# The first four blocks of queries in pieces of 128, 128 and 256 tokens, Wq's first half issued behind two tiles of x

## The chip, the cores and the metric

One core of a Trainium2 chip runs the kernel. The metric is the device time of one execution in microseconds (us). The engines are called PE (TensorE; PEld is its weight load), DVE (VectorE), ACT (ScalarE), POOL (GpSimd) and SP (SyncE, which here issues DMAs); a q behind a name is the engine's sequencer.

## What is computed

A gated cross-attention block and a mixture-of-experts layer, each added to x with a tanh gate. x has 2 x 512 tokens of 256 values, the context 2 x 1024, all in float32; there are 16 heads of 64.

```python
def attention(q, k, v, mask, Wq, Wk, Wv, Wo, bo):
    qh, kh, vh = heads_split(q @ Wq), heads_split(k @ Wk), heads_split(v @ Wv)
    dots = einsum('bhid,bhjd->bhij', qh, kh) * 64 ** -0.5
    dots = where(mask[:, None], -max, dots)
    out = einsum('bhij,bhjd->bhid', softmax(dots), vh)
    return heads_join(out) @ Wo + bo

x = x + tanh(g_xattn) * attention(layernorm(x), ctx, ctx, mask, Wq, Wk, Wv, Wo, bo)
x = x + tanh(g_ffn) * best_expert_of_8(layernorm(x))
```

The change touches only the start: the layernorm of the first batch of x and its product with Wq.

## The kernel before

Each engine runs an instruction stream of its own, written out in order; semaphores tie them together. P is 128, a tile is 128 tokens, QT = 4 tiles make a batch (N = 512), B = 2 batches. DC = 2 halves of the 256 values are contracted one after the other. The 1024 columns of Wq are M = 8 blocks of 128 (two heads each). A float32 matmul leaves two records in the trace, each with a weight load (PEld); a transpose leaves one.

SP issues four tiles of x (L416), Wq's first half (columns of blocks 0 to 3, L413), the mask of batch 0 (L408), Wq's second half, then mask and x of batch 1, Wk, Wv. Each tile of x has its own semaphore.

DVE runs first_variance(0), then for t = 1 to 3 first_variance(t) and first_norm(t - 1), then first_norm(3) (L1075 to L1079). first_variance(t) waits for tile t of x and computes its mean and variance (L1066, L1067). ACT takes the root (L726), and first_norm(t) waits for it and writes the normalized tile xn (L1071, L1072; in the trace xn appears as pT, whose memory it shares, and x as rows). Behind these DVE copies half of the transposed tokens from PSUM (L1082), then reduces the two masks (any_visible, L1012 to L1019) and finds from them which window of keys each batch sees (find_windows).

PE first runs nine filler matmuls on ones (keep_busy, L1522) while data is under way. xn_transposes(0, (2, 1, 0, 1)) transposes each tile as it becomes ready into banks 4 and 5 (L1534), with 2, 1, 0 and 1 fillers behind the tiles. ACT copies bank 4 to xnT (L728), DVE bank 5. Then project_q(0, m) for m = 0 to 7 multiplies Wq's block with all 512 tokens into bank m % 4 (L1606):

```python
last = nc.tensor.matmul(bank[m % 4], wq_sb[:, c, m * P:(m + 1) * P],
                        xnT[:, c, b * N:(b + 1) * N], start=(c == 0), stop=(c == DC - 1))
```

ACT or DVE copies each finished block to q_sb (L739, L1004). Within m = 4, visit_sums (L1542) adds up the masks' results, for which PE waits for DVE; find_windows follows on DVE, and SP loads the window of the context that it names. Behind m = 4 PE transposes the experts' first bias (L1885), which ACT's DMA queue has loaded (L729). ACT issues three more small loads behind it (L730 to L732); all wait in ACT's order for the copy L728. On ACT the gate (L849) needs them all.

The semaphore pro_ps counts the transposes (two for batch 0, two for batch 1), pro_act ACT's copies of them and pro_dve DVE's copy.

Of the kernel before, what the change touches and what calls it, by code (L numbers as in the profile page):

```python
# [29 lines left out]
P = 128  # L30
# [66 lines left out]
def flamingo_kernel(nc, x, ctx_in, mask, g_xattn, g_ffn, wq, wk, wv, wo, bo, wg, bg, w1, b1, w2, b2, out):  # L97
    B, N, D = x.shape
# [8 lines left out]
    DC = D // P  # L107
    IC = I // P
    QT = N // P
# [9 lines left out]
    M = INNER // P  # L119
# [16 lines left out]
    with ExitStack() as stack:  # L136
# [3 lines left out]
        def sem(name):  # L140
            return stack.enter_context(nc.semaphore(name))


        wq_sb = sb("wq_sb", [P, DC, INNER])
# [15 lines left out]
        ident = sb("ident", [P, P])  # L160
# [13 lines left out]
        xnT = sb("xnT", [P, DC, T])  # L174
# [35 lines left out]
        xn = pT[:].rearrange("p a h k n -> p (a h k n)").rearrange("p (t d) -> p t d", d=D)  # L210
# [44 lines left out]
        t_bank = stack.enter_context(nc.psum_tensor("t_bank", [P, 2, 512], F32))  # L255
        o_bank = stack.enter_context(nc.psum_tensor("o_bank", [P, 2, 512], F32))
        bank = [pair[:, i] for pair in (s_bank[0], s_bank[1], t_bank, o_bank) for i in range(2)]
# [15 lines left out]
        ln_ready = sem("ln_ready")  # L273
        dve_step = sem("dve_step")
        pro_ps = sem("pro_ps")
        pro_act = sem("pro_act")
        pro_dve = sem("pro_dve")
        visit_part = sem("visit_part")
        visit_ps = sem("visit_ps")
        visit_ready = sem("visit_ready")  # L280
# [17 lines left out]
        q_ps = sem("q_ps")  # L298
# [30 lines left out]
            return bank[2 + p % 2]  # L329

        V_ORDER = (0, 2, 3, 1)

        def xt2_bank(tt):
            return bank[4][:, (tt % 2) * D:(tt % 2 + 1) * D]
# [67 lines left out]
        def _(sp):  # L402
# [4 lines left out]
            def load_mask(b):  # L407
                sp.dma_start(mask_sb[:, b * QT:(b + 1) * QT, :],  # L408
                             mask[b].rearrange("(q p) k -> p q k", p=P)).then_inc(s_mask[b], 16)

            def load_wq(half):
                cols = slice(half * INNER // 2, (half + 1) * INNER // 2)
                sp.dma_start(wq_sb[:, :, cols], wq.rearrange("(c p) n -> p c n", p=P)[:, :, cols]).then_inc(s_wq[half], 16)  # L413

            for q in range(QT):
                sp.dma_start(x_sb[:, q, :], x[0, q * P:(q + 1) * P, :]).then_inc(s_x_tile[q], 16)  # L416
            load_wq(0)
            load_mask(0)
            load_wq(1)
            for b in range(1, B):  # L420
# [280 lines left out]
        def _(act):  # L701
# [19 lines left out]
                nc.scalar.copy(xnT[:, :, tt * P:(tt + 1) * P],  # L721
                               xt2_bank(tt).rearrange("p (c n) -> p c n", c=DC)).then_inc(xt2_sb, 1)

            for t in range(QT):
                act.wait_ge(first_var, t + 1)
                nc.scalar.activation(std[:, t:t + 1], rows[:, t, VAR:VAR + 1], ACT.Sqrt, bias=eps[:]).then_inc(first_std, 1)  # L726
            act.wait_ge(pro_ps, 1)
            nc.scalar.copy(xnT[:, 0, 0:N], bank[4]).then_inc(pro_act, 1)  # L728
            act.dma_start(b1_rows, b1).then_inc(s_b1, 16)  # L729
            act.dma_start(bo_sb[:], bo.unsqueeze(0).broadcast_to([P, D])).then_inc(s_small, 16)  # L730
            act.dma_start(bg_sb[:], bg.unsqueeze(0).broadcast_to([P, E])).then_inc(s_small, 16)
# [80 lines left out]
            def attend(S, n, slot, sums, fill, also):  # L812
# [5 lines left out]
                for u in range(AHEAD):  # L818
                    take_exp(S, g, u, sums)
                    act.wait_ge(S.v_ps, n * VU + (2 * u + 1))  # L820
                    nc.scalar.copy(*v_dst(V_ORDER[2 * u])).then_inc(S.v_act, 1)
                for u in range(PER):
# [64 lines left out]
            def rest(later_too):  # L887
# [3 lines left out]
                    take_ctxT(first, 0)  # L891
                else:
                    take_window_ctxT(0)
                act.wait_ge(pro_ps, 3)
                nc.scalar.copy(xnT[:, 0, N:T], bank[4]).then_inc(pro_act, 1)
                act.wait_ge(pro_ps, 4)
                nc.scalar.copy(xnT[:, 1, N:T], bank[5]).then_inc(pro_act, 1)
                for b in range(B):
                    if b > 0:
# [74 lines left out]
        def _(dve):  # L974
# [103 lines left out]
                first_norm(t - 1)  # L1078
            first_norm(QT - 1)  # L1079
            dve.sem_inc(var_ready, 1)  # L1080
            dve.wait_ge(pro_ps, 2)
            nc.vector.tensor_copy(xnT[:, 1, 0:N], bank[5]).then_inc(pro_dve, 1)  # L1082
            any_visible(0)
            any_visible(1)
            find_windows()
# [429 lines left out]
        def _(pe):  # L1515
# [3 lines left out]
            def keep_busy(count):  # L1519

                for _ in range(count):
                    nc.tensor.matmul(bank[0][:, 0:P], ones[:], ones[:], start=True, stop=True)  # L1522
# [3 lines left out]
            keep_busy(9)  # L1526
            pe.wait_ge(ident_ready, E + 3)

            def xn_transposes(b, between=(0,) * QT):

                for i in range(QT):
                    pe.wait_ge(ln_ready, b * QT + i + 1)
                    for c in range(DC):
                        last = nc.tensor.transpose(bank[4 + c][:, i * P:(i + 1) * P],  # L1534
                                                   xn[:, b * QT + i, c * P:(c + 1) * P], ident[:])
                        if i == QT - 1:
                            last.then_inc(pro_ps, 1)
                    keep_busy(between[i])

            def visit_sums():  # L1540
                pe.wait_ge(visit_part, B)
                nc.tensor.matmul(bank[6][0:1, 0:B * NB], ones[:, 0:1], visit_p[:].rearrange("p b c -> p (b c)"),  # L1542
                                 start=True, stop=True).then_inc(visit_ps, 1)

            xn_transposes(0, (2, 1, 0, 1))
            pe.wait_ge(s_wq[0], 16)
            pe.wait_ge(pro_act, 1)
            done = pe.alloc_register("pe_done")
            pe.reg_mov(done, 0)
            left = pe.alloc_register("pe_left")  # L1550
# [41 lines left out]
            def project_q(b, m):  # L1592
                if m >= 4:
                    pe.wait_ge(q_odd if m % 2 else q_even, b * KU + m // 2 - 1)
                elif b > 0:

                    pe.wait_ge(first.negm_ready, 4 * (b * PER - 1 + m // 2))
                if b == 0 and m == M // 2:
                    pe.wait_ge(s_wq[1], 16)
                for c in range(DC):  # L1600
                    if b == 0 and m == 4 and c == 1:
                        visit_sums()
                    if b == 0 and m == 0 and c == 1:

                        pe.wait_ge(pro_dve, 1)
                    last = nc.tensor.matmul(bank[m % 4], wq_sb[:, c, m * P:(m + 1) * P],  # L1606
                                            xnT[:, c, b * N:(b + 1) * N], start=(c == 0), stop=(c == DC - 1))
                last.then_inc(q_ps, 1)
# [25 lines left out]
            def attend_window(b, fill, also):  # L1634
# [76 lines left out]
                for u in range(1, 1 + KU):  # L1711
                    for i in range(2):
                        m = 2 * u - 2 + i
                        for c in range(DC):
                            last = nc.tensor.matmul(bank[u % 4][:, i * CK:i * CK + WK],  # L1715
                                                    wk_sb[:, c, m * P:(m + 1) * P], ctxT[:, c, 0:WK],
                                                    start=(c == 0), stop=(c == DC - 1))
                    last.then_inc(first.k_ps, 1)
                    also(f"k{u}")
                pe.wait_ge(s_wv, 16)  # L1720
                pe.wait_ge(pro_act, 3)
                pe.wait_ge(b1_ready, 1)
                if b > 0:
                    pe.wait_ge(x2_ready, b * QT)
# [28 lines left out]
            def attend(S, n, b, fill, also):  # L1753
# [56 lines left out]
                for u in range(1, 1 + KU):  # L1810
                    for i in range(2):
                        m = 2 * u - 2 + i
                        for c in range(DC):
                            last = nc.tensor.matmul(bank[u % 4][:, i * CK:(i + 1) * CK],
                                                    wk_sb[:, c, m * P:(m + 1) * P], ctxT[:, c, :],
                                                    start=(c == 0), stop=(c == DC - 1))
                    last.then_inc(S.k_ps, 1)
                    also(f"k{u}")
                pe.wait_ge(s_wv, 16)
                pe.wait_ge(pro_act, 3)  # L1820
                pe.wait_ge(b1_ready, 1)
                if b > 0:
                    pe.wait_ge(x2_ready, b * QT)
                project_v(V_ORDER[0])
                pe.wait_ge(S.k_act, n * 2 + 2)
# [51 lines left out]
                pe.wait_ge(first.pT_act, (b + 1) * (PER if later_too else M))  # L1877
                pe.wait_ge(first.pT_dve, (b + 1) * PER)

            for m in range(M):  # L1880
                project_q(0, m)
                if m == 4:
                    pe.wait_ge(s_b1, 16)
                    for ic in range(IC):
                        last = nc.tensor.transpose(bank[7][:, ic * E:(ic + 1) * E], b1_rows[:, ic * P:(ic + 1) * P],  # L1885
                                                   ident[0:E, 0:E])
                    last.then_inc(b1_ps, 1)
# [214 lines left out]
```

## Time and profile before

| | |
|---|---|
| median of 3 runs | 210.49 us (210.47 to 210.69) |
| span of the profiled execution | 216.8 us |
| PE busy | 196.8 us, 91% of the span |
| DVE busy | 125.5 us, 58% |
| ACT busy | 105.5 us, 49% |
| POOL busy | 89.5 us, 41% |

The profiled execution has no time of its own beside its span, which is longer than the median of the others. The profile has a page and views of the trace: the chain of waits goes back from the last instruction to what released each; a timeline lists an engine's instructions in order, merged where they repeat; the issues of DMAs come with the time to landing. Times in a view are from the span's start.

### The profile page before, as it was taken

To read this page: it belongs to the slowest core of one execution; us is meant where nothing else is said; L and a number is where in the kernel's file an instruction comes from. 1 tells how busy PE (TensorE), PEld (TensorE's weight loads), DVE (VectorE), ACT (ScalarE), POOL (GpSimd) and SP (SyncE) were. 2 spreads that over 40 slices of the span, in tenths; PEclk is the share of its full clock that TensorE was granted. 3 is DMA by queue.
4 is the path that set the end of the run, shared out by engine and by line. 5 is a ranking of instruction groups with operands and counts; after the bars stand their busy time and mean duration, and the time that the engine had idled before them with its cause. 6 is when DMAs were issued, how large, how long until landed. Compare 5 with 4: busy or idle time off the path is not lost.

```text
span 216.8 us, 3994 instructions
## 1 busy us (share of the span) xinstructions
PE 196.8 (91%) x1262; PEld 144.4 (67%) x1262; DVE 125.5 (58%) x526; ACT 105.5 (49%) x377; POOL 89.5 (41%) x129
## 2 busy tenths in 40 slices
PE   7899899799999999999997999989999996399940
PEld 7644576567765546888956667758889994289930
DVE  3896755998893321443279999887343450145420
ACT  3232618799994213022187999976312451135410
POOL 7000632577579600000007997689100057433460
PEclk9999999999999999999999999999999999559995
DMA  5993589999998001900000106000000014520011
GB/s 135 348 385 129 173 315 323 307 287 300 236 216 266 6 0 38 347 1 0 5 0 25 52 26 196 5 0 3 2 0 0 0 52 128 145 72 17 31 52 21
DMA packets 21505, 25.16 MB, mean 116 GB/s; under 512 B 1939, under 2 KB 19805, under 8 KB 21344
## 3 DMA queue, kind: packets, MB, share of 16 engines
q1 hardware_dynamic: 19456, 22.51, 35.2%
q0 software_dynamic: 1152, 2.12, 2.9%
q8 instruction: 13, 0.21, 0.5%
q10 hardware_dynamic: 864, 0.15, 0.4%
q14 instruction: 20, 0.16, 0.3%
HBM read 14.14 MB, written 11.68 MB: 119 GB/s over the span
## 4 chain that ended last, share of the span: by engine, by line
PE 78%; DVE 8%; ACT 5%; issue 4%; DMA 1%; POOL 1%; POOLq 0%; DVEq 0%; ACTq 0%
PE s_bank L1606 13%; PE o_bank L1561 13%; PE s_bank L1906 7%; PE o_bank L1689 7%; PE o_bank L1917 7%; PE t_bank L1663 7%; PE s_bank L1646 6%; PE s_bank L1715 4%; ACT probs L779 4%; PE o_bank L1682 4%; PE s_bank L1895 2%; PE t_bank L1697 2%; DVE probs L1249 1%; PE t_bank L1579 1%; DVE pT L1270 1%
## 5 line engine op out<-in xcount | busy, mean ns | idle before, releaser
L617 POOL TENSOR_TENSOR probs<-probs,r_col 128x512 f32<-128x512 f32 x32 | 33.4, 1043 | 62.1 <-DVE r_col L1260 61.7
L779 ACT ACTIVATE probs<-probs,negm_run 128x160 f32<-128x160 f32 x128 | 53.0, 416 | 5.1 <-DVE negm_run L1249 5.0
L1249 DVE CUSTOM_DVE_ANT_0 probs<-s_bank,maskneg 128x160 f32<-128x160 f32 x128 | 33.2, 318 | 5.8 <-PE s_bank L1646 5.6
L1606 PE MATMUL s_bank<-xnT,wq_sb 128*128 128x512 f32 x64 | 28.8, 598 | 0.5 <-ACT xnT L728 0.5
L1561 PE MATMUL o_bank<-wo_sb,oT 128*128 128x256 f32 x128 | 28.6, 379 | 0.0
L1561 PEld LDWEIGHTS o_bank<-wo_sb,oT 128*128 128x128 f32 x128 | 23.9, 190 | 3.5 <-issue 0.5
L779 ACT ACTIVATION_READ_ACCUMULATOR probs<-probs,negm_run 128x1 f32 x128 | 24.0, 187 | 0.0
L596 POOL DMA_INDIRECT out_dram<-oT x16 | 15.9, 996 | 15.8 <-DVE oT L1198 13.4
L1646 PE MATMUL s_bank<-k_sb,q_sb 64*128 64x160 f32 x256 | 22.3, 311 | 0.0
L1646 PEld LDWEIGHTS s_bank<-k_sb,q_sb 64*128 64x128 f32 x256 | 17.9, 186 | 4.8 <-issue 4.0
L1606 PEld LDWEIGHTS s_bank<-xnT,wq_sb 128*128 128x128 f32 x64 | 11.7, 190 | 13.6 <-issue 13.5
L1917 PE MATMUL o_bank<-oT,k_sb 128*128 128x256 f32 x64 | 17.6, 401 | 3.2 <-issue 3.2
L1198 DVE SCALAR_TENSOR_TENSOR oT<-o_bank,gate,oT 128x256 f32<-128x256 f32 x16 | 7.6, 482 | 22.0 <-PE o_bank L1917 17.6
L1663 PE MATMUL t_bank<-ident,probs 128*128 128x128 f32 x128 | 18.7, 284 | 1.7 <-issue 1.1
L1663 PEld LDWEIGHTS t_bank<-ident,probs 128*128 128x128 f32 x128 | 13.5, 141 | 8.7 <-issue 6.3
L1906 PE MATMUL s_bank<-k_sb,q_sb 128*128 128x128 f32 x128 | 18.8, 294 | 0.0
L581 POOL DMA_INDIRECT sorted_rows<-rows,place x8 | 8.0, 1006 | 24.0 <-DVE place L1142 22.2
L1906 PEld LDWEIGHTS s_bank<-k_sb,q_sb 128*128 128x128 f32 x128 | 17.3, 208 | 0.9 <-ACT k_sb L872 0.4
L1689 PE MATMUL o_bank<-pT,v_sb 128*64 128x256 f32 x128 | 17.5, 393 | 0.0
L881 ACT ACTIVATE k_sb<-s_bank,b1T 128x128 f32<-128x128 f32 x32 | 10.0, 364 | 14.1 <-PE s_bank L1906 9.4
L1917 PEld LDWEIGHTS o_bank<-oT,k_sb 128*128 128x128 f32 x64 | 11.4, 199 | 5.0 <-issue 3.8
L739 ACT COPY q_sb<-s_bank 128x512 f32<-128x512 f32 x10 | 5.8, 584 | 16.5 <-PE s_bank L1606 16.5
(155 smaller groups left out, 296.8 us busy)
## 6 DMA issues: line engine op xcount, KB each, us to landing
sorted_rows<-empty_row SPq DMA_DIRECT2D x8, 1040.0 KB, 14.9
oT<-in_L_ffn_W_dram SPq DMA_DIRECT2D x1, 2048.0 KB, 20.0
q_sb<-in_L_ffn_W_dram SPq DMA_DIRECT2D x1, 2048.0 KB, 8.3
oT<-sorted_rows SPq DMA_DIRECT2D x1, 1040.0 KB, 5.4
oT<-sorted_rows SPq DMA_DIRECT2D x8, 130.0 KB, 2.0
wq_sb<-in_L_xattn_Wq_dram SPq DMA_DIRECT2D x2, 512.0 KB, 6.1
mask_sb<-in_mask_BxSxS_bk_dram SPq DMA_DIRECT2D x2, 512.0 KB, 7.1
wk_sb<-in_L_xattn_Wk_dram SPq DMA_DIRECT2D x1, 1024.0 KB, 11.0
```

The costliest lines, as they stand in the source:

```text
L596: nc.gpsimd.indirect_dma_start(out=out_rows, in_=srow[g][:, p, 0:D], in_offset=None, out_offset=bass.IndirectOffsetOnAxis(ap=srow[g][:, p, ...
L617: nc.gpsimd.tensor_tensor(window_wide(u), window_wide(u), r.rearrange("p i h -> p (i h)") .unsqueeze(2).broadcast_to([P, 4, WIDE]), ALU.mu ...
L779: last = nc.scalar.activation(window_part(u, i, h), window_part(u, i, h), ACT.Exp, bias=negm_run[at], scale=-1.0, accum_out=l_run[at])
L881: last = nc.scalar.activation(hT[:, p % 2, at], hT_bank(p)[:, at], ACT.Gelu, bias=bias(ic))
L1249: nc.vector.tensor_tensor_reduce(window_part(u, i, h), s_bank[u % 2][:, h, i * CK:i * CK + WK], maskneg[:, q, 0:WK], -SCALE, LARGEST, ALU. ...
L1561: last = nc.tensor.matmul(bank[6 + tt % 2][:, 0:D], oT[:, b, m, q * P:(q + 1) * P], wo_sb[:, m, :], start=(m == 0), stop=(m == M - 1))
L1606: last = nc.tensor.matmul(bank[m % 4], wq_sb[:, c, m * P:(m + 1) * P], xnT[:, c, b * N:(b + 1) * N], start=(c == 0), stop=(c == DC - 1))
L1646: last = nc.tensor.matmul(s_bank[u % 2][:, h, i * CK:i * CK + WK], q_sb[head_rows[h], b, m, q * P:(q + 1) * P], k_sb[head_rows[h], m, 0:WK ...
L1663: last = nc.tensor.transpose(bank[4 + a][:, h * HALF + i * P:h * HALF + (i + 1) * P], window_wide(u)[:, 2 * i + h, :], ident[:])
L1689: last = nc.tensor.matmul(o_bank[head_rows[h], a, 0:HALF], v_sb[:, 0, at * DH:(at + 1) * DH], wide_pT[:, a, h, :], start=False, stop=True)
L1906: last = nc.tensor.matmul(hT_bank(e)[:, ic * P:(ic + 1) * P], w1_sb[:, e, c, ic * P:(ic + 1) * P], sxT[:, e % 2, c * P:(c + 1) * P], start ...
L1917: last = nc.tensor.matmul(bank[6 + p % 2][:, 0:D], hT[:, p % 2, ic * P:(ic + 1) * P], weights(ic), start=(ic == 0), stop=(ic == IC - 1))
```

## The change

SP issues two tiles of x, Wq's first half, then the other two tiles. PE's transposes of batch 0 go to other banks: tiles 0 and 1 to banks 6 and 7, tiles 2 and 3 to banks 4 and 5. Blocks 0 to 3 are computed in three pieces (FIRST_CUTS): tokens of tile 0, of tile 1, of tiles 2 and 3, each piece for all four blocks, into parts of banks 0 to 3. PE's order is now: transposes of tiles 0 and 1, wait for Wq's half, first piece, transposes of tiles 2 and 3, second piece, third piece, and blocks 4 to 7 as before. ACT takes the roots of tiles 0 and 1, copies tile 0 and tile 1, takes the roots of tiles 2 and 3 and copies both of these at once. DVE has no copy any more; its order is otherwise as it was. The fillers between the transposes are gone; the nine at the start stay. The counts of pro_ps and pro_act are lowered to fit.

```diff
@@ sync
-            for q in range(QT):
+            def load_x_tile(q):
                 sp.dma_start(x_sb[:, q, :], x[0, q * P:(q + 1) * P, :]).then_inc(s_x_tile[q], 16)
+
+            for q in range(2):
+                load_x_tile(q)
             load_wq(0)
+            for q in range(2, QT):
+                load_x_tile(q)
             load_mask(0)
             load_wq(1)
@@ scalar
-            for t in range(QT):
+            def first_root(t):
                 act.wait_ge(first_var, t + 1)
                 nc.scalar.activation(std[:, t:t + 1], rows[:, t, VAR:VAR + 1], ACT.Sqrt, bias=eps[:]).then_inc(first_std, 1)
-            act.wait_ge(pro_ps, 1)
-            nc.scalar.copy(xnT[:, 0, 0:N], bank[4]).then_inc(pro_act, 1)
+
+            def first_xT(k):
+
+                a, z = FIRST_CUTS[k], FIRST_CUTS[k + 1]
+                act.wait_ge(first_xt_ps, z)
+                src = t_bank[:, :, 0:(z - a) * P] if k == 2 else bank[6 + k][:, 0:DC * P].rearrange("p (c n) -> p c n", c=DC)
+                nc.scalar.copy(xnT[:, :, a * P:z * P], src).then_inc(first_xt_sb, 1)
+
+            for t in range(2):
+                first_root(t)
+            for k in range(2):
+                first_xT(k)
+            for t in range(2, QT):
+                first_root(t)
+            first_xT(2)
             act.dma_start(b1_rows, b1).then_inc(s_b1, 16)
@@ vector
-            dve.wait_ge(pro_ps, 2)
-            nc.vector.tensor_copy(xnT[:, 1, 0:N], bank[5]).then_inc(pro_dve, 1)
             any_visible(0)
@@ tensor
+            def first_transposes(tiles):
+
+                for i in tiles:
+                    pe.wait_ge(ln_ready, i + 1)
+                    for c in range(DC):
+                        dst = bank[6 + i][:, c * P:(c + 1) * P] if i < 2 else bank[4 + c][:, (i - 2) * P:(i - 1) * P]
+                        last = nc.tensor.transpose(dst, xn[:, i, c * P:(c + 1) * P], ident[:])
+                    last.then_inc(first_xt_ps, 1)
+
+            def first_queries(k):
+
+                at = slice(FIRST_CUTS[k] * P, FIRST_CUTS[k + 1] * P)
+                pe.wait_ge(first_xt_sb, k + 1)
+                for m in range(M // 2):
+                    for c in range(DC):
+                        last = nc.tensor.matmul(bank[m][:, at], wq_sb[:, c, m * P:(m + 1) * P], xnT[:, c, at],
+                                                start=(c == 0), stop=(c == DC - 1))
+                    if FIRST_CUTS[k + 1] == QT:
+                        last.then_inc(q_ps, 1)
+
...
-            xn_transposes(0, (2, 1, 0, 1))
+            first_transposes((0, 1))
             pe.wait_ge(s_wq[0], 16)
-            pe.wait_ge(pro_act, 1)
+            first_queries(0)
+            first_transposes((2, 3))
+            first_queries(1)
+            first_queries(2)
...
-                    if b == 0 and m == 0 and c == 1:
-
-                        pe.wait_ge(pro_dve, 1)
...
-            for m in range(M):
+            for m in range(M // 2, M):
                 project_q(0, m)
```

## Rows read from the trace of the kernel before

**Rows 1.** The page: the chain by engine and line; weight loads of L1606.

```profile
PE 78%; DVE 8%; ACT 5%; issue 4%; DMA 1%; POOL 1%; POOLq 0%; DVEq 0%; ACTq 0%
PE s_bank L1606 13%; PE o_bank L1561 13%; PE s_bank L1906 7%; PE o_bank L1689 7%; PE o_bank L1917 7%; PE t_bank L1663 7%; PE s_bank L1646 6%; PE s_bank L1715 4%; ACT probs L779 4%; PE o_bank L1682 4%; PE s_bank L1895 2%; PE t_bank L1697 2%;
...
L1606 PEld LDWEIGHTS s_bank<-xnT,wq_sb 128*128 128x128 f32 x64 | 11.7, 190 | 13.6 <-issue 13.5
```

**Rows 2.** The chain in order of time: start us, us, what.

```profile
9.28 7.96 PE s_bank L1606 x18
17.24 0.20 PE o_bank L1542 x2
...
24.07 0.87 PE t_bank L1534 x8
```

**Rows 3.** Timeline of SP: start us, us, what was issued.

```profile
0.79 1.81 SPq L416 DMA_DIRECT2D rows<-in_x_dram  x4
2.63 0.43 SPq L413 DMA_DIRECT2D wq_sb<-in_L_xattn_Wq_dram  x1
```

**Rows 4.** Issues alone in a stretch, each: KB, us from issue to landing.

```profile
rows<-in_x_dram SPq DMA_DIRECT2D x1, 128.0 KB, 3.1
wq_sb<-in_L_xattn_Wq_dram SPq DMA_DIRECT2D x1, 512.0 KB, 5.0
mask_sb<-in_mask_BxSxS_bk_dram SPq DMA_DIRECT2D x1, 512.0 KB, 6.2
```

**Rows 5.** Timeline of DVE, columns as above and idle time with its releaser.

```profile
5.33 0.42 DVE L1066 BATCH_NORM_STATS2 stats<-rows 128x6 f32<-128x256 f32 x1
...
6.05 0.41 DVE L1072 TENSOR_SCALAR pT<-rows 128x256 f32<-128x256 f32 x1
...
7.62 0.41 DVE L1072 TENSOR_SCALAR pT<-rows 128x256 f32<-128x256 f32 x1
...
9.35 2.35 DVE L1012 TENSOR_REDUCE rowmin<-mask_sb 128x64 f32<-128x1024 uint16 x2
```

**Rows 6.** Timeline of ACT: root of tile 3, copy of the transposed tokens.

```profile
7.05 0.29 ACT L726 ACTIVATE std<-rows,eps 128x1 f32<-128x1 f32 x1 [0.75 <-DVE rows L1067]
8.46 0.58 ACT L728 COPY xnT<-t_bank 128x512 f32<-128x512 f32 x1 [1.11 <-PE t_bank L1534]
```

**Rows 7.** Timeline of PE: fillers, tile 0's transposes, fillers.

```profile
1.21 3.92 PEld L1522 LDWEIGHTS s_bank<-ones 128*128 128x128 f32 x18 [1.21 <-POOL first_w L538]
...
5.57 0.66 PE L1534 MATMUL t_bank<-ident,pT 128*128 128x128 f32 x2
...
7.09 0.31 PEld L1522 LDWEIGHTS s_bank<-ones 128*128 128x128 f32 x2
```

**Rows 8.** Late PE: timeline; chain; windows (PE, PEld, DVE, ACT, POOL busy, clock, DMA).

```profile
193.22 1.74 PEld L1906 LDWEIGHTS s_bank<-k_sb,q_sb 128*128 128x128 f32 x8
195.97 0.97 PEld L1906 LDWEIGHTS s_bank<-k_sb,q_sb 128*128 128x128 f32 x8
...
162.98 3.46 PE o_bank L1561 x16
182.30 3.18 issue
189.99 1.11 PE s_bank L1895 x4
...
194.00:194.80 0.80, 0.80 (x6) 0.80 (x5) 0.00 (x0) 0.14 (x1) 0.00 (x0) 0.50 0.00 0
194.80:196.00 1.20, 1.20 (x9) 1.05 (x9) 0.00 (x0) 0.62 (x2) 0.00 (x0) 0.99 0.00 0
```

**Rows 9.** Timeline of DVE: the last of its mask work.

```profile
16.31 0.19 DVE L1019 TENSOR_TENSOR visit_p<-fullb,blockmin 128x32 f32<-128x32 f32 x1
```

**Rows 10.** Issues of ACT's queue: KB, us from issue to landing.

```profile
bo_sb<-in_L_xattn_bo_dram ACTq DMA_DIRECT2D x1, 128.0 KB, 6.9
wg_sb<-in_L_ffn_Wg_dram ACTq DMA_DIRECT2D x1, 8.0 KB, 9.4
```

More of the change, by code:

```diff
@@ L276, in flamingo_kernel @@
         pro_act = sem("pro_act")
-        pro_dve = sem("pro_dve")
+        first_xt_ps = sem("first_xt_ps")
+        first_xt_sb = sem("first_xt_sb")
         visit_part = sem("visit_part")
@@ L331, in flamingo_kernel @@
         V_ORDER = (0, 2, 3, 1)
+        FIRST_CUTS = (0, 1, 2, QT)
         def xt2_bank(tt):
@@ L893, in rest @@
                     take_window_ctxT(0)
-                act.wait_ge(pro_ps, 3)
+                act.wait_ge(pro_ps, 1)
                 nc.scalar.copy(xnT[:, 0, N:T], bank[4]).then_inc(pro_act, 1)
-                act.wait_ge(pro_ps, 4)
+                act.wait_ge(pro_ps, 2)
                 nc.scalar.copy(xnT[:, 1, N:T], bank[5]).then_inc(pro_act, 1)
@@ L1527, in _, with xn_transposes @@
             pe.wait_ge(ident_ready, E + 3)
-            def xn_transposes(b, between=(0,) * QT):
+            def first_transposes(tiles):
[14 more added lines that the diff above has]
+                        last.then_inc(q_ps, 1)
+            def xn_transposes(b):
                 for i in range(QT):
@@ L1537, in xn_transposes @@
                             last.then_inc(pro_ps, 1)
-                    keep_busy(between[i])
             def visit_sums():
@@ L1720, in attend_window @@
                 pe.wait_ge(s_wv, 16)
-                pe.wait_ge(pro_act, 3)
+                pe.wait_ge(pro_act, 2)
                 pe.wait_ge(b1_ready, 1)
@@ L1819, in attend @@
                 pe.wait_ge(s_wv, 16)
-                pe.wait_ge(pro_act, 3)
+                pe.wait_ge(pro_act, 2)
                 pe.wait_ge(b1_ready, 1)
```

## Prediction

> **What bounds the kernel now.** I read the chain of waits first. PE holds 78% of it, and the query projection (L1606) is its largest line [rows 1]. In order of time [rows 2], PE's chain begins in earnest at 9.28 us with 18 projection records in 7.96 us (0.43 us each at 512 columns). It goes on at 17.24 with the visit sum (L1542), then the other projection records, and at 24.07 the next transposes. Between 9.28 and 24.9 PE hardly stands still, so what the change does to the end of the first four blocks reaches the end of the kernel one for one. Ahead of 9.28 the chain alternates between DVE and DMA. So the stage to work out is 0 to 17 us, on five queues: SP's issues, the landings, DVE, ACT, PE.
>
> SP issues four tiles of x from 0.79, 0.45 us apart, then Wq's first half at 2.63 [rows 3]. The tiles land 3.1 us or less after issue (the last, issued at 2.15, at about 5.25), Wq's half 5.0 after (7.65), the first mask, issued at 3.1, at 9.3 [rows 4]: in the order of issue. DVE does statistics of tile t+1 before the normalization of tile t: statistics of tile 2 at 5.33, normalization of tile 1 at 6.05 to 6.46, the last one at 7.62 to 8.03 [rows 5]. ACT's roots need 0.29 us each, its 512-column copy 0.58 [rows 6]. On PE [rows 7] the 18 filler records from 1.21 take 3.92 us of weight loads, 0.218 each; from 7.09 on two take 0.31 (0.155 each).
>
> **Pieces themselves.** The first four blocks are 16 records of 512 columns (16 x 0.43 = 6.88 us). They become 16 + 16 records of 128 and 16 of 256 columns. No row has L1606 at 128 columns; the nearest, L1906 with its own weight load per record, takes 0.97 us for 8 (0.121), and L1561 at 256 columns 3.46 for 16 (0.216) [rows 8]. The sum at the full clock is 1.94 + 1.94 + 3.46 = 7.34, 0.46 more than now. If each record cost its whole 0.19 us weight load [rows 1] it would be 3.04 + 3.04 + 3.46 = 9.54, 2.7 more. I take 0.121, the spacing of a stream of the same shape; it can't be below 0.43/4 = 0.108 (7.96/18 at 512 columns, by the columns), which would be 0.4 less in all.
>
> **The issue order.** Wq's half is issued at 1.70, tiles 2 and 3 at 2.15 and 2.6; masks and all behind keep their times. Wq's half took 2.4 us from the last tile's landing to its own (5.25 to 7.65). Put behind tile 1 (landing 4.2) it lands at 6.6, and tile 2, one 128 KB tile later (0.45), at 7.1, tile 3 at 7.5. Bounds for tile 2: 5.2 (its old 3.0 us from issue) and 7.65 (as if nothing were gained from the earlier start). I take 7.1, as the landings stand in the order of issue in [rows 4].
>
> [...]
>
> **DVE.** Its order is not changed: statistics of tile 2 stand ahead of the normalization of tile 1. So tile 1, landed at 4.2 (its issue at 1.24 plus 3), waits for tile 2. From statistics of tile 2 to the end of normalization 1 are 1.13 us (5.33 to 6.46 [rows 5]): it ends at 7.1 + 1.13 = 8.25 instead of 6.46. PE has both transposes ahead of the first queries, so it starts these only behind it: weight load 0.1 later, two transposes 0.43 at the half clock (below), first query record at 8.8. Wq's half (6.6) and the copy of tile 0 are long there. Hence the first piece starts 0.5 us earlier than now (9.28), not 2 us.
>
> **ACT.** Root 2 now stands behind the copy of tile 1. That copy needs tile 1's transposes (0.1 to the weight load and 0.66 for two, as tile 0's [rows 7]): 9.05; copy 0.58 at most (that of 512 columns), root 0.29, reciprocal and normalization 0.7 (ACT's root end 7.34 to 8.03 [rows 5, 6]): normalization 2 ends at 10.6, 3 at about 11.2. PE is in the first piece until then, so it waits for neither.
>
> **The clock.** The page prints a granted clock of 1.0 for the start, but the records' spacing says otherwise. Late in the kernel, records of 128 columns are 1.74/8 = 0.218 us apart where the granted clock is 0.50 (1.2 GHz), and 0.97/8 = 0.121 where it is 1.00 (2.4 GHz) [rows 8]. The fillers at the start stand at 0.218, so they run at the 1.2 GHz level until about 7.1, 5.9 us after the first record, with PE kept busy nearly throughout. In the tail the level is 0.50 behind a wait of 3.18 us (from 182.30 on), and rises at 194.8, 4.8 us after dense work began again at 189.99 [rows 8]. The change removes the fillers between the transposes. Then PE works from 1.21 to about 6.0, stands for 2.3 us until 8.35, and starts again. I take it that the level is still 1.2 GHz there, and that it rises as in these two places, 4.8 to 5.9 us after work began: at 13.2 to 14.2, taken as 13.7 (an estimate from two cases). First piece 16 x 0.218 = 3.49: 8.8 to 12.3. Four transposes 0.87: 13.15. Second piece: 2.5 records to 13.7, 13.5 x 0.121 = 1.63: 15.35. Third piece 3.46: 18.8. Now the four blocks end at 17.24 - 2 x 0.43 = 16.4 by the chain [rows 2]. The shift is +2.4 us.
>
> **Copies and waits that go.** DVE loses its copy. It starts on the mask at 11.2 instead of 9.35 [rows 5], needs 7.15 us to its last visit row (9.35 to 16.50 [rows 9]), so 18.35; PE comes to the visit sum at 18.8 + 0.86 = 19.65, covered by 1.3 us. ACT's four small issues (L729 to L732) stand behind its last copy, which moves from 8.46 [rows 6] to about 13.2; bo needs 6.9 us to land, wg 9.4 [rows 10]. b1, first of them, shows no landing; by bo's it would be there at 20.1. PE wants it after m = 4, a second behind the visit sum: 17.24 + 1.1 + 2.4 = 20.7 (cover 0.6; were it gone, up to 2.5 by wg's time). wg would land at about 24, when ACT gets to the gate behind the statistics of the second batch, itself late by 2.4. Cost 0.
>
> **The tail.** A shift moves its work against the clock's fall and rise. If the rise keeps its distance from the restart at 189.99, nothing is added. Up to 194.8 the level is half; a dense stretch more or fewer at the half level is worth up to 1 us either way (8 records, 1.74 against 0.97 [rows 8]). I take 0.
>
> **Sum.** +2.4 us. The profiled execution has a span of 216.8 us and no other time; it is 6.3 above the median of 210.49, and the stretch here is absolute time, so I add it to the median: 212.9 us. Scaled by the ratio of the two it would be 212.8.
>
> **Rivals.** (1) The clock is at its full level when the first piece starts, since 4.8 us of work lay ahead and the hole is only 2.3 (the wait in the tail was 3.18). Then the first piece runs from 8.6 to 10.5, normalization 3 ends at 10.5 to 10.9 (the transposes end sooner), second piece 11.0 to 12.9, third to 16.4: no loss on PE, but DVE is late next: mask work from 10.7 ends at 17.85, so the visit sum is at 17.95 instead of 17.24: +0.7, 211.2 us. Against it: the spacing above. Chance 0.22.
> (2) The other side: tile 2 is not held up. If it lands at 5.2, normalization 1 ends at 6.5 as now, the first piece starts at 7.1 at the full clock, normalization 3 ends at 8.9, third piece ends at 15.3, 1 us earlier. The gain is capped by DVE, whose mask lands at 9.3 and whose rows are there at 16.5 at the earliest, so the visit sum is at 16.6 instead of 17.24: -0.6, 209.9 us. It decides from a landing of tile 2 before about 6.2 (6.2 + 3.6 from its landing to the last normalization + 7.15 + 0.1 = 17.05) and needs the full clock; at the half clock the same landing gives about +0.6. Chance of a visible gain 0.12; of a time between, no visible change, 0.13.
> (3) As forecast but with tile 2 at 7.65 and the rise at 14.2 or later, or the tail against it: +3.0 to +3.5, 213.5 to 214.0. It is the upper part of my own case; the two together 0.50. Anything else, above 214: 0.03.
>
> **Numbers.** Under 0.2% (0.42 us) a measurement of this kernel can't tell a difference from none. Faster 0.12, same 0.13, slower 0.75. The likeliest case alone reaches from 211.7 to 214.0; with rival 1 and half of the no-change cases, 210.5 to 214.0.
>
> **What would show it.** The trace after should have: statistics of tile 2 at about 7.1 with DVE idle ahead of it; first query record at 8.8, thus no earlier than 8.5; its 128-column records 0.218 apart, and 0.12 from 13 to 14 us on; the end of the third piece at 18.8; the visit sum waiting for PE and not for DVE. The forecast is wrong if tile 2 lands before 6.2, or if the first piece's records stand at 0.11 to 0.14.

## The result

The changed kernel takes 211.89 us (median of 7 runs, 211.26 to 213.38) against 210.47 us (210.14 to 210.73) before: a ratio of 1.0068, 95% interval 1.0043 to 1.0094, thus 0.9 to 2.0 us slower. The forecast was slower with a chance of 0.75, and 212.9 us.

The profiled execution after took 211.92 us with a span of 210.2. The span before was 216.8, so the two spans say the opposite of the times; a second profile of the kernel before (below, c1) settled that: the long tail belonged to that one execution. I therefore compare the first 160 us with either profile of before and the tail with c1 alone.

The chain of waits after, in order of time (start us, us, what):

```profile
2.16 5.32 DMA rows<-in_x_dram
...
7.51 0.44 DVE stats L1086
...
8.24 0.42 DVE pT L1092
...
8.70 0.69 PE o_bank L1553 x2
9.39 2.90 PE s_bank L1562 x16
12.29 0.44 PE t_bank L1553 x4
12.73 5.24 PE s_bank L1562 x32
17.97 0.86 PE s_bank L1643 x2
18.83 0.20 PE o_bank L1579 x2
...
25.65 0.87 PE t_bank L1572 x8
```

The chain begins with the DMA of tile 2, issued at 2.16 and landed 5.3 us later, where a tile took 3.1 before [rows 4]. Wq's half, issued just ahead of it at 1.69, took 5.4 us and landed at about 7.1 (forecast 6.6). Behind tile 2's landing come its statistics, the normalization of tile 1, the transposes of tile 1 and only then the first piece (L1562, 16 records). The visit sum is at 18.83, 17.24 before [rows 2], and the transposes of the second batch at 25.65 instead of 24.07: +1.59 and +1.58 us. The shift stays: the output projection of batch 1 starts at 152.51, 150.93 before.

DVE after (start us, us, idle time with its releaser in brackets) against [rows 5]:

```profile
4.96 0.43 DVE L1086 BATCH_NORM_STATS2 stats<-rows 128x6 f32<-128x256 f32 x1 [0.67 <-DMA rows<-in_x_dram]
...
7.51 0.43 DVE L1086 BATCH_NORM_STATS2 stats<-rows 128x6 f32<-128x256 f32 x1 [1.41 <-DMA rows<-in_x_dram]
...
8.24 0.41 DVE L1092 TENSOR_SCALAR pT<-rows 128x256 f32<-128x256 f32 x1
...
10.03 0.16 DVE L1091 RECIPROCAL rows<-std 128x1 f32<-128x1 f32 x1 [0.82 <-ACT std L733]
...
11.07 2.33 DVE L1032 TENSOR_REDUCE rowmin<-mask_sb 128x64 f32<-128x1024 uint16 x2
...
18.04 0.19 DVE L1039 TENSOR_TENSOR visit_p<-fullb,blockmin 128x32 f32<-128x32 f32 x1
```

DVE waits 1.41 us for tile 2, while tile 1 (statistics at 4.96) lies ready to be normalized. Later it waits 0.82 us for ACT, whose root of tile 2 stands behind its copy of tile 1. It gets to the mask at 11.07 instead of 9.35.

PE after: weight loads, and windows (PE, PEld, DVE, ACT, POOL busy, then the granted clock and the DMA share):

```profile
1.21 3.78 PEld L1540 LDWEIGHTS s_bank<-ones 128*128 128x128 f32 x18 [1.21 <-POOL first_w L545]
...
8.70 0.29 PEld L1553 LDWEIGHTS o_bank<-ident,pT 128*128 128x128 f32 x2 [2.29 <-DVE pT L1092]
8.97 3.13 PEld L1562 LDWEIGHTS s_bank<-xnT,wq_sb 128*128 128x128 f32 x16
...
5.00:8.00 3.00, 0.59 (x4) 0.20 (x2) 1.49 (x6) 0.67 (x2) 0.00 (x0) 1.00 1.06 380
8.07:11.40 3.33, 2.70 (x13) 2.70 (x14) 2.36 (x10) 0.75 (x3) 0.00 (x0) 0.52 1.07 364
11.60:14.00 2.40, 2.40 (x23) 2.40 (x23) 2.33 (x5) 0.59 (x1) 0.00 (x0) 1.00 1.08 393
```

The weight loads stop for 2.29 us ahead of tile 1's transposes (the matmul records for 2.05). In 5 to 8 us PE works 0.59 us of 3, and from 8.2 to 11.6 the granted clock is at its half level, 0.50: just when the first piece runs. That piece needs 3.1 us; where the views print 1.00 and the records stand 0.11 to 0.12 apart, the same 16 take 1.95 us (e4) and 2.02 (e5 below).

### The profile page after: what moved, and what is told of

It is laid out like the page before. It is cut to its first block, busy times and chain, and to the rows that moved or that the text cites. A ratio compares the mean times of both kernels' runs of the same rounds, so it can differ in the third digit from the quotient of the medians.

```text
span 210.2 us, 4043 instructions
## 1 busy us (share of the span) xinstructions
PE 192.6 (92%) x1286; PEld 144.8 (69%) x1286; DVE 125.2 (60%) x525; ACT 106.1 (50%) x379; POOL 89.7 (43%) x129
## 4 chain that ended last, share of the span: by engine, by line
PE 79%; DVE 6%; ACT 5%; DMA 3%; issue 2%; POOL 1%; SPq 1%; POOLq 0%; DVEq 0%; ACTq 0%
PE o_bank L1601 13%; PE s_bank L1643 10%; PE o_bank L1726 7%; PE t_bank L1700 7%; PE s_bank L1943 7%; PE s_bank L1683 6%; PE o_bank L1954 6%; PE s_bank L1752 4%; ACT probs L799 4%; PE s_bank L1562 4%; PE o_bank L1719 4%; DMA rows<-in_x_dram 3%; PE s_bank L1932 2%; PE t_bank L1734 2%; DVE probs L1267 1%
## 5 line engine op out<-in xcount | busy, mean ns | idle before, releaser
L1643 PE MATMUL s_bank<-xnT,wq_sb 128*128 128x512 f32 x48 | 21.9, 599 | 0.0
L1943 PE MATMUL s_bank<-k_sb,q_sb 128*128 128x128 f32 x128 | 17.2, 277 | 0.1
L1954 PE MATMUL o_bank<-oT,k_sb 128*128 128x256 f32 x64 | 16.4, 383 | 0.0
L1943 PEld LDWEIGHTS s_bank<-k_sb,q_sb 128*128 128x128 f32 x128 | 15.7, 192 | 0.9 <-issue 0.4
L1643 PEld LDWEIGHTS s_bank<-xnT,wq_sb 128*128 128x128 f32 x48 | 8.7, 190 | 9.2 <-issue 9.0
L1192 DVE SCALAR_TENSOR_TENSOR rows<-o_bank,gate,rows 128x256 f32<-128x256 f32 x8 | 3.9, 483 | 16.7 <-PE o_bank L1601 16.7
L1726 PEld LDWEIGHTS o_bank<-pT,v_sb 128*64 128x64 f32 x128 | 7.6, 136 | 7.9 <-issue 5.3
```

The source lines that it names most:

```text
L1726: last = nc.tensor.matmul(o_bank[head_rows[h], a, 0:HALF], v_sb[:, 0, at * DH:(at + 1) * DH], wide_pT[:, a, h, :], start=False, stop=True)
L1943: last = nc.tensor.matmul(hT_bank(e)[:, ic * P:(ic + 1) * P], w1_sb[:, e, c, ic * P:(ic + 1) * P], sxT[:, e % 2, c * P:(c + 1) * P], start ...
L1954: last = nc.tensor.matmul(bank[6 + p % 2][:, 0:D], hT[:, p % 2, ic * P:(ic + 1) * P], weights(ic), start=(ic == 0), stop=(ic == IC - 1))
```

## The experiments

Theory A: the loss comes from tile 2. It lands behind Wq's half, DVE has its statistics ahead of tile 1's normalization, and PE's first piece waits for tile 1. Theory B: the half clock in the first piece, left without fillers, adds to it. Rivals: the smaller records themselves; the issue order alone. The column before has the kernel before, timed beside each run on the same chip. Times are medians; the ratio and its interval are estimated from the single runs, so the ratio can differ from that of the two medians by up to 0.2% (e4: 1.0071 against 1.0054). The changed kernel itself was timed once, 1.4 us above its before (210.47); the other runs are best compared with it by their distance from their own.

| run | edit | us | before | ratio, 95% interval |
|---|---|---|---|---|
| e1 | changed kernel, old issue order | 211.42 | 210.61 | 1.0033 [1.0010, 1.0057] |
| e2 | before, new issue order | 214.35 | 210.61 | 1.0181 [1.0151, 1.0212] |
| e3 | changed, DVE's order turned | 210.18 | 210.61 | 0.9976 [0.9960, 0.9993] |
| e4 | changed, six fillers in the gap | 211.74 | 210.61 | 1.0071 [1.0042, 1.0099] |
| e5 | e3 and two more fillers | 209.48 | 210.64 | 0.9954 [0.9938, 0.9970] |
| e6 | e1 and four fillers | 210.91 | 210.64 | 1.0013 [0.9996, 1.0030] |
| e7 | before without its fillers between | 213.13 | 210.64 | 1.0105 [1.0080, 1.0130] |
| e8 | e5, visit sum in m = 5 | 210.48 | 210.64 | 1.0006 [0.9982, 1.0030] |
| e9 | e1 and six fillers | 211.32 | 210.68 | 1.0033 [1.0017, 1.0049] |
| e10 | before with more fillers | 210.67 | 210.68 | 1.0000 [0.9987, 1.0012] |
| e11 | e5, old issue order | 210.96 | 210.63 | 1.0018 [1.0001, 1.0035] |
| c1 | before, second profile | 210.71 | 210.68 | one run |

**e1, the old issue order in the changed kernel.**

```diff
-            for q in range(2):
+            for q in range(QT):
                 load_x_tile(q)
             load_wq(0)
-            for q in range(2, QT):
-                load_x_tile(q)
```

> The changed kernel with the old issue order (four tiles of x, then Wq's first half); the pieces, ACT's order and the removed fillers stay. Theory (the loss comes from tile 2 landing behind Wq's half, for which DVE and so tile 1 wait): tile 2 is there at 5.2, DVE normalizes tile 1 by 6.5, the first piece waits for Wq's half alone (7.65), and the visit sum comes at 16.6 (full clock) to 17.9 us (half clock), against 17.24 in before: -0.6 to +0.6 us, about 210.5 us, with a wide spread of the runs. Rival (the pieces themselves, 48 records with a weight load each in place of 16, are the cost): stays at +1.0 or more, 211.5 us or above.

Measured: 211.42 us, 0.8 above before, with a spread from 209.79 to 212.06. Its chain starts the first piece at Wq's landing:

```profile
2.63 5.15 DMA wq_sb<-in_L_xattn_Wq_dram
7.79 0.04 issue
7.83 3.40 PE s_bank L1560 x16
```

Tile 2 no longer holds anything, but the first piece takes 3.40 us, 0.21 per record, the half level's spacing (0.218 beside a granted 0.50 [rows 8]). So the issue order is not the whole loss: its removal gives back 0.6 of 1.4 us, and even the two intervals overlap (up to 1.0057 and from 1.0043). The windows of this profile print a granted clock of 1.00 over the first piece; the last section says why the spacing is to be believed instead. The median lies between theory (up to +0.6) and rival (+1.0); this run alone decided nothing.

**e2, the new issue order alone in the kernel before.**

```diff
-            for q in range(QT):
-                sp.dma_start(x_sb[:, q, :], ...)
-            load_wq(0)
+            for q in range(2):
+                sp.dma_start(x_sb[:, q, :], ...)
+            load_wq(0)
+            for q in range(2, QT):
+                sp.dma_start(x_sb[:, q, :], ...)
```

> The kernel before with the new issue order alone (two tiles of x, Wq's first half, two tiles); nothing else. Theory: tile 2 lands at 7.5, so DVE's normalizations 1, 2 and 3 end at about 8.7, 9.3 and 10.3 instead of 6.5, 7.5 and 8.0, the first 512-column record comes at 11.4 instead of 9.28: +2.1 us, 212.6 us (the pieces of the change hide part of this). Rival (the issue order is harmless, the pieces are the cost): within 0.4 us of before, 210.5 us.

Measured: 214.35 us, +3.7. The issue order is anything but harmless. From its chain:

```profile
2.16 5.06 DMA rows<-in_x_dram
...
11.35 8.86 PE s_bank L1608 x18
```

The first 512-column record is at 11.35, as theory A said (11.4), +2.1 us. The 18 records then take 8.86 us instead of 7.96: another 0.9 at the half clock (granted 0.50 from 9.7 to 13.2), which I had not counted. The visit sum is at 20.20, 3.0 late; the rest up to 3.7 is not placed.

**e3, DVE's order turned.**

```diff
             first_variance(0)
-            for t in range(1, QT):
-                first_variance(t)
-                first_norm(t - 1)
-            first_norm(QT - 1)
+            first_variance(1)
+            first_norm(0)
+            first_norm(1)
+            first_variance(2)
+            first_variance(3)
+            first_norm(2)
+            first_norm(3)
```

> The changed kernel with DVE's order turned: statistics 0 and 1, normalizations 0 and 1, then statistics 2 and 3, normalizations 2 and 3. Theory (DVE's wait for tile 2 ahead of the normalization of tile 1 passes the late landing on to PE): tile 1 is transposed by 7.0, the first piece starts at Wq's landing (7.1) instead of 9.2, DVE gets to the mask at 9.7 instead of 11.07, the visit sum comes at 17.0 to 17.4 instead of 18.76: -1.4 to -1.7 us against the changed kernel, about 210.4 us. Rival (the half clock and the pieces are the cost, not the start): less than 0.5 us gained, 211.4 us or above.

Measured: 210.18 us, 0.4 under its before, where the changed kernel was 1.4 above: 1.7 to 1.9 us gained. Theory A holds: no work was added or removed, only the order of DVE's statistics and normalizations changed. From its chain and DVE's timeline:

```profile
5.78 1.12 PE o_bank L1556 x4
6.90 0.10 issue
7.00 3.75 PE s_bank L1565 x16
...
17.30 0.20 PE o_bank L1582 x2
```

```profile
5.75 0.41 DVE L1092 TENSOR_SCALAR pT<-rows 128x256 f32<-128x256 f32 x1
6.79 0.43 DVE L1086 BATCH_NORM_STATS2 stats<-rows 128x6 f32<-128x256 f32 x1 [0.63 <-DMA rows<-in_x_dram]
```

Tile 1 is normalized at 5.75, ahead of the wait for tile 2; the first piece starts at 7.00 instead of 9.2. It still takes 3.75 us, and its 16 weight loads 3.49, 0.218 each, the half level's spacing. The kernel has all the smaller records and is no slower than the kernel before, so they are not the loss.

**e4, fillers in the gap of the changed kernel.**

```diff
                     last.then_inc(first_xt_ps, 1)
+                    if i == 0:
+                        keep_busy(6)
```

> The changed kernel with six filler matmuls (12 records on ones) behind tile 0's transposes, where PE stands idle for 2.3 us. Theory (half clock in the first piece costs PE about 1.1 us, and makes the wide spread of the changed kernel's runs, 211.26 to 213.38): the first piece takes 2.0 us instead of 3.1, but DVE's mask results (18.23) are late next, so the visit sum is at 18.35 instead of 18.76: -0.4 us against the changed kernel's median, 211.5 us, and a spread under 0.6 us. Rival (the clock does not matter here): same median as the changed kernel, 211.9, and the same spread.

Measured: 211.74 us, 1.1 above its before (1.5 by the ratio) where the changed kernel was 1.4 above, and a spread of 211.26 to 213.29, no narrower. The medians show no gain from the clock here: they fit the rival as well as the theory. In its profile the first piece takes 1.95 us instead of 3.1, as expected, and the next wait shows:

```profile
8.38 1.95 PE L1564 MATMUL s_bank<-xnT,wq_sb 128*128 128x128 f32 x16
...
17.45 0.27 PE L1581 MATMUL o_bank<-visit_p,ones 128*1 128x64 f32 x2 [0.54 <-DVE visit_p L1039]
```

PE waits 0.54 us for DVE's mask results, so part of what the clock gives is not collected (tile 2 was 0.6 us earlier in this profile than in the changed kernel's, so the two visit sums, 17.45 and 18.76, can't be compared directly). The expected narrowing did not come; what sets the spread is not shown.

**e5, turned order and two more fillers.** On top of e3:

```diff
-            keep_busy(9)
+            keep_busy(10)
...
                     last.then_inc(first_xt_ps, 1)
+                    keep_busy((0, 1, 0, 0)[i])
```

> DVE's turned order (statistics 0 and 1, normalizations 0 and 1, then 2 and 3) in the changed kernel, and PE kept busy up to the first piece: ten fillers at the start instead of nine, one behind tile 1's transposes. Theory (what is left is the half clock of the first piece, 3.75 us where the full clock takes 1.95): the first piece ends 1 to 1.8 us sooner in most runs, then DVE's mask results (16.5 to 16.6) are late next: visit sum at 16.7 instead of 17.23, -0.5 us against the turned order alone, 209.7 us; against the kernel before -0.9 us. Rival (the clock is not changed by so few fillers, or does not matter): 210.2 us.

Measured: 209.48 us (209.30 to 210.31), 1.2 us (0.46%) under its before, 0.7 more than e3; the best of all. From PE's timeline:

```profile
7.06 2.02 PE L1566 MATMUL s_bank<-xnT,wq_sb 128*128 128x128 f32 x16
...
16.27 0.27 PE L1583 MATMUL o_bank<-visit_p,ones 128*1 128x64 f32 x2 [0.53 <-DVE visit_p L1039]
```

The first piece starts at 7.06 and takes 2.02 us instead of 3.75. Theory B holds here, and PE waits for DVE at the visit sum, as expected: it is at 16.27, against 17.11 in c1, 0.8 us ahead.

**e6, old issue order and four fillers.** On top of e1, `keep_busy((2, 2, 0, 0)[i])` behind each tile's transposes.

> The changed kernel with the old issue order (four tiles of x, then Wq's half) and two fillers behind each of tile 0's and tile 1's transposes. Theory (with the old issue order alone 211.4 us, 0.8 above before, stem from the first piece at the half clock, 3.4 us): the first piece takes 2.0 us, the third ends by 15.7, DVE's mask results at 16.8 (mask landing 9.64) are next: visit sum at 16.9, -0.8 us against that kernel, 210.6 us or less. Rival (the 0.8 us are the 48 smaller records): 211.2 us or above.

Measured: 210.91 us (209.98 to 211.74). 0.5 us under e1, not 0.8: the theory's number is missed by 0.3, the rival's as well. In the profile the first piece takes 2.05 us and the visit sum is at 16.47, released by DVE's chain, which starts with the mask's landing at 9.23. In that execution (210.69 us) the visit sum is 0.6 us ahead of c1's (17.11) and the time is the same. The lead is kept up to the last output row, issued at 201.66 against 202.31 in c1, and is lost behind it: the span ends 7.3 us after that issue, 6.6 in c1. Why is open; see e11.

**e7, the kernel before without its fillers between the transposes.**

```diff
-            xn_transposes(0, (2, 1, 0, 1))
+            xn_transposes(0)
```

> The kernel before without its four fillers between the transposes (two behind tile 0, one behind tile 1, one behind tile 3). Theory (the change's removal of them costs by itself): the clock rises later in part of the runs, the first 512-column records take 0.86 instead of 0.43 us until it does, and the median is 0.3 to 1.3 us above before, 211.0 to 211.8 us, with a spread over 1 us. Rival (the fillers do nothing): 210.5 us, spread as before.

Measured: 213.13 us, +2.5, twice what I expected at most. Its chain and windows:

```profile
9.39 10.58 PE s_bank L1606 x18
```

```profile
5.00:7.90 2.90, 1.22 (x6) 0.60 (x6) 2.72 (x11) 0.80 (x3) 0.00 (x0) 0.99 0.93 299
8.00:11.00 3.00, 2.30 (x4) 1.13 (x5) 2.22 (x3) 0.59 (x1) 0.00 (x0) 0.50 1.05 361
11.00:14.70 3.70, 3.70 (x6) 1.41 (x5) 3.56 (x8) 0.59 (x1) 0.00 (x0) 0.51 1.07 388
14.80:17.00 2.20, 2.20 (x7) 0.99 (x6) 1.60 (x6) 0.59 (x1) 0.00 (x0) 1.00 1.06 396
```

The level is full in 5 to 7.8 us, with PE at work for 1.22 us of the 2.9 up to 7.9, falls at 7.8 and rises only at 14.7: 18 records take 10.58 us instead of 7.96. Four fillers of 0.2 to 0.4 us each carry 2.5 us. The change removes them too; in it the level is back at 11.6. The level is down for 3.4 us there instead of 6.8; the pieces give PE dense work from 9.2 on, but no run shows whether that is why.

**e8, the visit sum one block later in e5.**

```diff
-                    if b == 0 and m == 4 and c == 1:
+                    if b == 0 and m == 5 and c == 1:
```

> The same as the turned order with fillers, and the visit sum one block later, within m = 5. Theory (with a fast first piece DVE's mask results are the bound): PE does not wait for them, the projection of batch 0 ends 0.6 to 0.8 us earlier, and the window of the context, asked for 0.4 us later, still lands before PE needs it: -0.4 us against that kernel, 209.3 us. Rival (PE is the bound there, not DVE): no change; if the context load is late, +0.3 us.

Measured: 210.48 us (209.60 to 212.15), 1.0 above e5. A miss. PE does not wait, but the visit sum comes at 17.85 instead of 16.27, and all that hangs on it on DVE (the search of the windows, the second batch's statistics) becomes the chain:

```profile
17.92 0.22 PE o_bank L1583 x2
...
20.27 1.32 DVE stats L1006 x4
...
23.04 1.41 PE t_bank L1576 x8
```

PE's short wait for DVE was the cheaper end of the trade: I had priced the context load behind the visit sum, but not the second batch's normalization, queued on DVE behind it. In this profile that makes the transposes of the second batch end at 24.45 instead of 24.03, 0.4 us; the other 0.6 us of the median are not placed.

**e9, old issue order with more fillers.** On top of e1, `keep_busy(10)` at the start and `keep_busy((2, 3, 0, 0)[i])`.

> The changed kernel with the old issue order and PE kept busy more firmly than in the run with two and two fillers: ten at the start, two behind tile 0's transposes, three behind tile 1's. Theory (once PE is at the full clock at its first piece, DVE's mask work, which waits for the mask's landing at 9.3, is the bound, whether Wq's half is there at 7.1 or 7.7): visit sum at 16.5 to 16.7, 209.6 us, as with the new issue order, DVE's turned order and fillers (209.5), and a spread under 0.6 us. Rival (Wq's earlier landing is what pays there): 210.1 us or above.

Measured: 211.32 us (210.56 to 212.14): the rival's side. In its profile Wq's half and the mask land late (first piece at 8.18, mask work at 9.64), the first piece takes 2.05 us, and the visit sum is at 16.86. That Wq's earlier landing is what pays, the rival's cause, is not shown by this. And e9 has the ratio of e1, 1.0033: with the old issue order the first piece at the full clock did not show in the medians here, and in e6 only in part.

**e10, the kernel before with more fillers.** `keep_busy(10)` and `(2, 2, 1, 2)` in place of `(2, 1, 0, 1)`.

> The kernel before with more fillers: ten at the start, and 2, 2, 1 and 2 behind the four tiles' transposes. Theory (before already runs its first 512-column records at the full clock, so more fillers can only delay the transposes by 0.1 us): 210.6 us, within 0.3. Rival (part of what the best kernel gains is only steadier clock, not the pieces): 210.0 us or less.

Measured: 210.67 us against 210.68. Its 18 records take 7.96 us here as in before [rows 2], so the kernel before is at the full clock in its first projection already; e5's gain is not one of fillers alone.

**c1, the kernel before again.** No edit.

> The kernel before, unchanged, for a second profile: the first one has a wait of 3.18 us and a stretch at the half clock in the tail that the changed kernel's profile does not have. Theory (that tail is one execution's disturbance, and everything from the first projection on is only shifted): span near 208.7, no half clock between 180 and 195 us, the visit sum at 17.2 again. Rival (the tail belongs to the kernel before and the change shortens it): the wait and the half clock are there again.

Measured: span 208.9, time 210.71, visit sum at 17.11. Where [rows 8] have a wait of 3.18 us from 182.30 and work starting again at 189.99, this chain has

```profile
181.10 1.86 PE o_bank L1917 x8
...
183.91 0.45 PE s_bank L1895 x2
```

and the granted clock is 1.00 from 175 to 200. The tail of the first profile belonged to one execution. Against c1 the changed kernel's last output row is at 203.91 instead of 202.31: +1.6 us, the shift of the start. Up to there its tail is neither better nor worse; its span ends 1.3 us after c1's.

**e11, e5 with the old issue order.** The edit of e1 on e5, and three fillers behind tile 1's transposes instead of one, to fill the longer wait for Wq.

> The best kernel so far (turned order on DVE, ten fillers at the start, 209.48 us) with the old issue order (four tiles of x, then Wq's half) and three fillers behind tile 1's transposes instead of one. Theory (Wq's half behind two tiles of x pays once DVE does not wait for tile 2: PE's first piece starts at 7.06 with 1.5 us in hand against DVE, while with the old order it starts at Wq's landing, 7.8 to 8.2, and has 0.1 to 0.5 us in hand, so a late landing or a late clock passes through): 210.5 to 211.3 us, spread over 1 us, as in the two runs with the old order. Rival (what made those two slow was DVE's order or ACT's): 209.7 us or less.

Measured: 210.96 us (210.23 to 211.62), 1.5 us above e5. The issue order of the change pays, once DVE does not wait for tile 2. The run also answers a rival to e3, that the turned order is better whatever the issue order: with the old issue order and fillers, DVE's old order stood 0.3 and 0.6 us above its before (e6, e9) and the turned one stands 0.3 above (e11). With the new issue order turning it gained 1.7 to 1.9. So it pays where tile 2 is late. But the reason I gave for the gap to e5 is not shown. In e11's profile (210.85 us) the first piece starts at 7.83, takes 2.05 us, and the visit sum is at 16.49, only 0.2 behind e5. The rest is lost late, where DVE waits for rows of the experts' tokens:

```profile
177.94 2.51 DMA sorted_rows<-rows,place
...
180.85 2.82 DMA oT<-sorted_rows
183.67 0.03 issue
183.70 0.52 DVE xnT L1202
```

In e5 that DMA is not on the chain, and the same normalization begins at 182.60. It does not come with the old issue order alone: e3, with the new order, has the same late rows on its chain,

```profile
178.68 2.43 DMA sorted_rows<-rows,place
...
185.62 0.63 DVE xnT L1204
```

and e6, with the old one, has not. In all the profiles but e8's the distance from c1 that PE has at the visit sum stays the same to within 0.1 us up to 173 us (the first profile of before included), so what a start gains or loses arrives there; behind it single executions differ by some tenths of a microsecond either way, in these rows and behind the last output row. It stays open why e1, e6, e9 and e11, all with the old order, lie 1.4 to 1.9 us above e5, when their visit sums are only 0.2 to 1.4 us behind its own.

## Why the forecast was right in direction and too large

**What held.** The step that carried the forecast was that tile 2 lands behind Wq's half and that DVE passes this on to tile 1. Its statistics began at 7.51; I had 7.1, with 7.65 as the bound. Normalization 1 ended at 8.65 (8.25 forecast), the first record came at 9.19 (8.8). e3 shows the cause: turning DVE's order gives 1.7 us or more. ACT's part was right too: normalization 3 ended at 11.15 (11.2), the mask work began at 11.07 (11.2), the last visit row was there at 18.23 (18.35), and DVE did not decide, as PE came later. The shift ran one for one to the last output row (+1.59, +1.58, +1.6). The cost of the small loads on ACT's queue was nothing, as taken.

The order of landings, which I had from [rows 4] alone, held in the traces: in each of the six profiles with the new issue order Wq's half landed 4.7 to 5.4 us after its issue at 1.69, and tile 2, issued at 2.16, landed 4.6 to 5.3 us after that, 0.3 to 0.4 us behind Wq's half. They show the order and not its cause. Tile 2's statistics started between 6.79 and 7.51 in these six (e3 6.79, e4 6.92, e5 6.96, e8 7.01, e2 7.25, after 7.51), against 5.27 to 5.42 in seven with the old issue order and DVE's old order. Rival 2, a landing before 6.2, never occurred.

**What failed: the size of the clock's term.** I took PE to be at the half level up to 13.7 us, from the spacing at the start and two rises, each 4.8 to 5.9 us after work began. The prediction gives the two levels in GHz; the views print shares of the full clock, 0.50 and 1.00, and no run shows a figure in GHz. By the windows above, and by tile 0's two weight loads (0.20 us in all, tile 1's 0.29), the level was at full in the middle of the gap, fell at 8.2, and was back at 11.6, 2.9 us after PE's work began again at 8.70. The trace's first record of the level, full, is at 4.79, where the spacing of the last fillers falls from 0.21 to 0.12 us: 3.6 us after the first filler, not 5.9 as in the kernel before. So it was at the half level in the first piece, as forecast, but by another way and for a shorter time. By term: first record 0.39 later than forecast; first piece 3.1 instead of 3.49; four transposes 0.44 instead of 0.87; second piece 5.24 - 3.46 = 1.78 instead of 2.2, since the level was full throughout and a record takes 0.111, not 0.121. That is +0.39 - 0.39 - 0.43 - 0.42 = -0.85, and the third piece ends at 17.97 instead of 18.8. Thus +1.6 in the trace instead of +2.4, and +1.4 in the medians. Part of this agreement is luck: the late first record hid a third of the error of the clock's terms (1.24 us), and in that execution tile 2's statistics were 0.3 to 0.7 us later than in the five others with the new issue order.

**What the forecast missed.** It counted the fillers that go away only as a reason why the clock might not be up, with no price of their own. e7 shows it: 2.5 us in the kernel before. There the removal of four fillers of 0.2 to 0.4 us, which looks like that of idle work, cost more than they were long. In the changed kernel, with dense work behind the gap, six fillers in the gap made no clear difference to the median (e4), and two more took 0.7 us off once DVE's order was turned (e5 against e3). I also read the tail of before as the kernel's own; it was one execution's. It did no harm, as I took 0 for it, but two of the prices of the clock came from it.

**The rivals.** Rival 1 (full clock, +0.7) did not occur in the profile. e4, which makes its premise true, shows its mechanism: PE waits for DVE's mask work at the visit sum. Whether some of the seven timed runs (211.26 at the lowest, +0.8) went this way can't be seen.

## What to carry to other kernels

The load moved ahead was paid here by what stood first in DVE's order on a load behind it (statistics of tile 2 at 7.51 us instead of 5.33): follow each displaced transfer to the instruction that waits for it, and see what is queued behind that instruction. Here the same change is 0.7% slower with DVE's order as it was, 0.2% faster with it turned, and 0.5% faster with two more fillers. Give removed filler matmuls a price of their own when real work starts right behind them (2.5 us in e7), and take a second profile of the kernel before, before its tail is read (span 208.9 us in c1, 216.8 in the first).

## What was not expected of the hardware

PE's granted clock fell from full to half in a gap that followed 4 us of filler matmuls, with PE at work 0.59 us of 3.0 in the changed kernel and 1.22 us of 2.9 in e7, and came back only 3.4 us later in the one and 6.8 us later in the other.

The granted clock that the views print at the start of a trace can be wrong for a long stretch: ahead of the trace's first record of the level they print 1.00. That record is at 4.31 us in c1 and 4.79 in the changed kernel, but at 7.09 in the first profile of before, and at 10.70 in e1 and 10.65 in e3. In these two the records of the first piece stand about 0.21 us apart up to it, the half level's spacing, under a printed 1.00. It shows in the fillers too: 18 weight loads take 3.92 us before [rows 7], 3.78 after. Before and c1 are one kernel, so the time of the first rise differs between executions by 2.8 us at least, and what one profile shows of the clock in the first piece is that execution's. Landings of the same DMA differ between executions by up to 0.8 us: released by the first mask's landing, DVE's reduction started at 9.26 in e6 and at 10.06 in e10.
